# Sums of W with a on GpSimd, x(1) loaded behind W, and the order of the first groups in a graph attention layer

**Trace summary.** The page is one execution under the profiler, slowest core; times in us unless marked ns, Lnnn a source line. Parts: engine busy times, 40 slices in busy tenths (PEclk is TensorE's granted clock), DMA queues, the critical chain, the costliest instruction groups (busy, mean ns, idle before and its releaser), DMA issues.

```text
span 1496.2 us, 25761 instructions
## 1 busy us (share of the span) xinstructions
PE 1477.8 (99%) x6603; PEld 1224.6 (82%) x6603; DVE 1413.3 (94%) x1950; ACT 1363.4 (91%) x1899; POOL 1308.0 (87%) x568
## 2 busy tenths in 40 slices
PE   6999999999999999999999999999999999999998
PEld 5878888888888888888888888888888888888887
DVE  7879999999999999999999999999999999999996
ACT  7979989899889998899988998899988999889985
POOL 2569988899988999899998999889998999989995
PEclk9999999999999999999999999999999999999999
DMA  9367666565855577555765558556775557655682
GB/s 321 121 255 259 236 246 249 199 207 199 210 198 196 198 208 211 188 201 205 200 204 203 202 198 214 191 196 198 209 210 194 202 204 198 209 187 197 200 219 87
DMA packets 119581, 307.83 MB, mean 206 GB/s; under 512 B 34144, under 2 KB 52832, under 8 KB 119408
## 3 DMA queue, kind: packets, MB, share of 16 engines
q1 hardware_dynamic: 90112, 299.65, 57.7%
q0 software_dynamic: 29152, 7.37, 5.8%
q10 hardware_dynamic: 272, 0.26, 0.1%
HBM read 290.46 MB, written 25.20 MB: 211 GB/s over the span
## 4 chain that ended last, share of the span: by engine, by line
PE 98%; DVE 1%; DMA 1%; issue 0%; ACT 0%; DVEq 0%
PE psum L1107 31%; PE psum L1113 31%; PE psum L1109 31%; PE psum L1041 3%; PE psum L1031 1%; DMA x_sb<-x 1%; DVE stats L658 0%; PE psum L1063 0%; PE psum L1175 0%; DVE ring L793 0%; DVE ring L932 0%; DVE r_buf L798 0%; DVE ring L713 0%; PE psum L1149 0%; PE psum L1167 0%
## 5 line engine op out<-in xcount | busy, mean ns | idle before, releaser
L419 POOL TENSOR_TENSOR p_lo<-ring,p_hi 128x1024 fp32r<-128x1024 f32 x512 | 1246.2, 2488 | 124.4 <-ACT p_hi L562 116.6
L1107 PE MATMUL psum<-p_hi,node_hi 128*128 128x512 f32 x2048 | 798.6, 390 | 0.3 <-DVE ring L753 0.3
L1109 PE MATMUL psum<-p_hi,node_lo 128*128 128x512 f32 x2048 | 797.4, 389 | 0.0
L540 ACT ACTIVATE psum<-r_buf,neg_f,f 128x512 f32<-128x512 f32 x1022 | 753.3, 766 | 38.6 <-DVE ring L807 38.0
L807 DVE SCALAR_TENSOR_TENSOR ring<-psum,f,ring 128x512 f32<-128x512 f32 x1022 | 719.4, 746 | 48.6 <-ACT psum L540 36.0
L824 DVE TENSOR_TENSOR psum<-psum,ring 128x1024 f32<-128x1024 f32 x504 | 616.0, 1222 | 0.1
L562 ACT ACTIVATE p_hi<-ring 128x1024 fp32r<-128x1024 f32 x511 | 538.9, 1055 | 63.1 <-PE psum L1113 60.9
L1113 PE MATMUL psum<-p_lo,node_hi 128*128 128x512 f32 x2048 | 552.8, 389 | 1.6 <-POOL p_lo L419 1.6
L1113 PEld LDWEIGHTS psum<-p_lo,node_hi 128*128 128x128 f32 x2048 | 384.7, 188 | 82.0 <-POOL p_lo L419 2.1
L1107 PEld LDWEIGHTS psum<-p_hi,node_hi 128*128 128x128 f32 x2048 | 384.9, 188 | 80.9 <-issue 0.8
L1109 PEld LDWEIGHTS psum<-p_hi,node_lo 128*128 128x128 f32 x2048 | 384.9, 188 | 79.4
(11 more groups left out here) (93 smaller groups left out, 209.2 us busy)
## 6 DMA issues: line engine op xcount, KB each, us to landing
ring<-adj_t SPq DMA_DIRECT2D x256, 1024.0 KB, 4.7
x_sb<-x SPq DMA_DIRECT2D x16, 512.0 KB, 5.7
out<-ring SPq DMA_DIRECT2D x16, 512.0 KB, 3.0
out<-acc POOLq DMA_DIRECT2D x28, 256.0 KB, 4.5
r_buf<-r_rows SPq DMA_DIRECT2D x7, 512.0 KB, 5.5
ring<-x_plus_hw SPq DMA_DIRECT2D x1, 1024.0 KB, 5.2
out<-ring SPq DMA_DIRECT2D x3, 256.0 KB, 2.2
r_buf<-a SPq DMA_DIRECT2D x1, 256.0 KB, 3.8
```

Source lines behind the costliest of these rows:

```text
L419: nc.gpsimd.tensor_tensor(p_lo[:, k % LS, :], ring_f[:, k, :], p_hi[:, k % HS, :].bitcast(F32), ALU.subtract).then_inc(p_lo_ready, 1)
L540: nc.scalar.activation(psum[:, W0 + half, :], r_buf[:, row, half * 512:(half + 1) * 512], ACT.Relu, bias=neg_f1[:, bass.ts(jt, 1)], scale= ...
L1107: nc.tensor.matmul(psum[:, bank, :], node_hi[:, jt, features(bank)], p_hi[:, jt % HS, columns(bank)], start=(jt == 0), stop=False)
L1109: nc.tensor.matmul(psum[:, bank, :], node_lo[:, jt, features(bank)], p_hi[:, jt % HS, columns(bank)], start=False, stop=False)
```

**Old kernel.**

| | before |
|---|---|
| time, median of 3 (lowest to highest) | 1497.96 us (1497.64 to 1498.18) |
| the profiled execution, its own time / its span | 1497.93 us / 1496.2 us |
| granted TensorE clock, mean | 0.999 |
| busy: PE, DVE, ACT, POOL | 99%, 94%, 91%, 87% |
| TensorE busy, 0 to 10 / 10 to 20 / 20 to 30 / 30 to 40 us | 0.99 / 8.02 / 9.35 / 10.00 us |
| the chain that ended last, by engine | PE 98%, DVE 1%, DMA 1% |

**Reference program.**

```python
def reference(x, adj, W, a):                    # x (8192, 256) f32, adj (8192, 8192) int32, a (512, 1)
    node = jnp.maximum(_layernorm(x), 0.0)
    h = node @ W
    s1 = h @ a[:256, 0]
    s2 = h @ a[256:, 0]
    e = jax.nn.leaky_relu(s1[:, None] + s2[None, :], negative_slope=0.01)
    e = jnp.where(adj > 0, e, -9000000000000000.0)
    att = jax.nn.softmax(e, axis=1)
    return x + h + att @ node
```

**Patch.** GpSimd multiplies W with both halves of `a` (four instructions of 256 elements per partition) and adds halves to quarters (512 and 256 elements); VectorE reduces the last 64 to the two columns of `wx`. x(1) is issued right behind W. On VectorE the scales of group g - 1 stand among the statistics of group g from group 1 on, and the first products are taken at other places. On ScalarE `high_node(g)` stands at the end of group g, where `high_node(g + 1)` stood, and the first groups are written out in a new order. TensorE turns both pairs of group 0 before its first product.

```diff
--- before.py
+++ after.py
@@ -254,8 +254,9 @@
             for q in range(NQ):
                 sp.dma_start(wx[q * SQ:(q + 1) * SQ, :, 0:F], w.rearrange("(q k b) n -> q b k n", k=KF, b=SQ)[q])\
                     .then_inc(weights_loaded, 16)
+            load_x(1, 1)
             sp.wait_ge(x_loaded[0], 16)
-            for s in range(1, XS):
+            for s in range(2, XS):
                 load_x(s, s)
             with sp.Fori(1, NI) as i:
                 for s in range(XS):
@@ -382,6 +383,16 @@
                                     pattern=[[-1, P]], channel_multiplier=1).then_inc(ident_ready, 1)
             nc.gpsimd.memset(ones[:, :], 1.0).then_inc(ones_ready, 1)
             nc.gpsimd.memset(ones_r[:, :].bitcast(F32), 1.0).then_inc(ones_ready, 1)
+
+            pool.wait_ge(weights_loaded, 16 * (NQ + 1))
+            for k in range(KF):
+                for s in range(2):
+                    nc.gpsimd.tensor_tensor(products[:, 2 * k + s, :], wx[:, k, 0:F], a_row[:, s, :], ALU.mult)\
+                        .then_inc(wx_ready, 1)
+            for n, part in enumerate((F // 2, F // 4)):
+                pool.wait_ge(wx_ready, KF * 2 + n)
+                nc.gpsimd.tensor_tensor(products[:, :, 0:part], products[:, :, 0:part], products[:, :, part:2 * part],
+                                        ALU.add).then_inc(wx_ready, 1)
 
             def low_node(g, s):
 
@@ -504,8 +515,7 @@
                 copy_turned(g, 1, ahead == 0)
                 if ahead >= 3:
                     root(g + 3, s + 3)
-                if ahead >= 1:
-                    high_node(g + 1, (s + 1) % XS)
+                high_node(g, s)
 
             root(0, 0)
             nodes(0, 0, False)
@@ -513,12 +523,24 @@
             root(1, 1)
             copy_turned(0, 1)
             nodes(1, 1, False)
+            root(2, 2)
             high_node(0, 0)
-            root(2, 2)
+            copy_turned(1, 0)
+            nodes(2, 2, False)
             root(3, 3)
+            copy_turned(1, 1)
             high_node(1, 1)
-            for s in range(1, XS):
-                group(s, s, free=(s + 1 >= XS))
+            copy_turned(2, 0)
+            nodes(3, 3, False)
+            root(4, 4)
+            copy_turned(2, 1)
+            high_node(2, 2)
+            copy_turned(3, 0)
+            root(5, 5)
+            nodes(4, 0)
+            copy_turned(3, 1)
+            root(6, 6)
+            high_node(3, 3)
             with act.Fori(1, NI - 1) as i:
                 for s in range(XS):
                     group(i * XS + s, s)
@@ -716,34 +738,50 @@
             statistics_and_variance(0, 0)
             scales(0, 0)
 
-            dve.wait_ge(weights_loaded, 16 * (NQ + 1))
-            for k in range(KF):
-                for s in range(2):
-                    nc.vector.tensor_tensor_reduce(out=products[:, 2 * k + s, :], in0=wx[:, k, 0:F],
-                                                   in1=a_row[:, s, :], scale=1.0, scalar=0.0, op0=ALU.mult, op1=ALU.add,
-                                                   accum_out=wx[:, k, F + s:F + s + 1]).then_inc(wx_ready, 1)
-            statistics_and_variance(1, 1)
-            scales(1, 1)
-            statistics_and_variance(2, 2)
-            statistics_and_variance(3, 3)
-            scales(2, 2)
+            def statistics_among_scales(g, s, loaded, later=0):
+
+                dve.wait_ge(x_loaded[s], loaded)
+                for k in range(G):
+                    last = statistics(g, k)
+                    if k == G - 1:
+                        last.then_inc(stats_done, 1)
+                    if k >= later:
+                        scale_step(g - 1, (s + 3) % XS, k - later)
+                for n in range(G - later, 5):
+                    if n == 2 and g == 3:
+                        take_h(0, 0, 0)
+                    scale_step(g - 1, (s + 3) % XS, n)
 
             def group(g, s, stored=None, loaded=None, ahead=4):
 
 
                 take_h(g, s, 0, stored)
                 if ahead >= 4:
-                    dve.wait_ge(x_loaded[s], loaded)
-                    for k in range(G):
-                        last = statistics(g + 4, k)
-                        if k == G - 1:
-                            last.then_inc(stats_done, 1)
-                        scale_step(g + 3, (s + 3) % XS, k)
-                    scale_step(g + 3, (s + 3) % XS, G)
+                    statistics_among_scales(g + 4, s, loaded)
                     variance(g + 4, s)
                 elif ahead == 3:
                     scales(g + 3, (s + 3) % XS)
                 take_h(g, s, 1)
+
+            dve.wait_ge(x_loaded[1], 16)
+            for k in range(G):
+                last = statistics(1, k)
+            last.then_inc(stats_done, 1)
+            variance(1, 1)
+            dve.wait_ge(wx_ready, KF * 2 + 2)
+            nc.vector.tensor_reduce(wx[:, :, F:FD], products[:, :, 0:F // 4].rearrange("p (k s) f -> p k s f", s=2), AX_X,
+                                    ALU.add).then_inc(wx_ready, 1)
+            statistics_among_scales(2, 2, 16)
+            variance(2, 2)
+            statistics_among_scales(3, 3, 16, later=2)
+            variance(3, 3)
+            take_h(0, 0, 1)
+            statistics_among_scales(4, 0, 32, later=2)
+            take_h(1, 1, 0)
+            variance(4, 0)
+            take_h(1, 1, 1)
+            statistics_among_scales(5, 1, 32, later=2)
+            variance(5, 1)
 
             def take_last_h(pair):
 
@@ -755,7 +793,7 @@
                                         x_sb[:, T - G + PG * pair:T - G + PG * (pair + 1), :],
                                         ALU.add).then_inc(h_used, 1)
 
-            for s in range(XS):
+            for s in range(2, XS):
                 group(s, s, loaded=32)
             with dve.Fori(1, NI - 1) as i:
                 for s in range(XS):
@@ -1042,15 +1080,19 @@
                                             wx[:, kf, :], start=(kf == 0), stop=(kf == KF - 1))
                 last.then_inc(h_ready, 1)
 
-            turn_pair(0, 0, 0)
-            pe.wait_ge(wx_ready, KF * 2)
+            for pair in range(PG):
+                turn_pair(0, 0, pair)
+            pe.wait_ge(wx_ready, KF * 2 + 3)
+            for pair in range(PG):
+                product(0, pair)
+            turn_pair(1, 1, 0)
             with pe.Fori(0, NI - 1) as i:
-                for s in range(XS):
-                    turn_pair(i * XS + s, s, 1)
+                for s in range(1, XS + 1):
+                    turn_pair(i * XS + s, s % XS, 1)
                     product(i * XS + s, 0)
                     turn_pair(i * XS + s + 1, (s + 1) % XS, 0)
                     product(i * XS + s, 1)
-            for s in range(XS - 1):
+            for s in range(1, XS - 1):
                 g = (NI - 1) * XS + s
                 turn_pair(g, s, 1)
                 product(g, 0)
```

**Estimate beforehand.** TensorE was taken to bound the stage from 24.5 us on, so only an earlier product of group 2 could help. 1497.96 - 1.3 gave about 1496.7 us, range 1495.2 to 1498.0.

**Outcome.** Change in run time: +0.19%.

| | before | after |
|---|---|---|
| time, median of 20 (lowest to highest) | 1498.24 us (1497.41 to 1499.37) | 1500.97 us (1500.16 to 1501.88) |
| ratio, with 95% interval | | 1.0019 [1.0013, 1.0025] |
| span of the profiled execution | 1496.2 us | 1498.9 us |
| first product of the second stage starts (PE, L1107 / L1149) | 89.03 us | 89.38 us |
| ScalarE's last store: issue starts / takes | 1492.70 / 0.44 us | 1493.19 / 2.56 us |

What follows compares the result with a forecast made beforehand.

Steps and rivals of the forecast that it cites:

- the 0.2% that had a chance of 0.89: Whole kernel: time within 0.2% (3.0 us) of before, chance 0.89; faster by more 0.08, slower 0.03.
- All that follows should shift by as much.: From group 2's product at 24.52 us on: TensorE bounds the stage, so everything later moves by what that product gains.
- GpSimd's sums: Start of the kernel: W lands about 7.0 us, then GpSimd's products and adds take 4.2 us, with waits about 4.4.
- VectorE's reduction: Start of the kernel, behind GpSimd's sums: VectorE's small reduction ends near 11.8 us.
- Group 0's first product: Start, TensorE: moves from 10.81 to about 11.9 us, with its second pair following at once.
- Group 1's normalization: Start, behind VectorE's reduction: begins near 13.8 us instead of 13.21.
- group 1's product: Start, TensorE, after ScalarE's normalization, rounding and copy: begins near 17.8 us instead of 19.17.
- group 2's product: Start, TensorE, after copies at about 20.7 and 22.3 us: begins near 23.0 us instead of 24.52.
- The remaining gain: After group 2's product: ScalarE, about 4.1 us a group, gives back a little while TensorE catches up, leaving 1.3 us.
- the rounding of the last group: Before the first exponentials: it moves behind its copy into ScalarE's wait and should cost nothing.
- The strongest way to the other side: Start: GpSimd's sums 2 us longer, VectorE and group 1 held up, 0.5 us slower, 1498.5 us; chance of slower 0.03.

**Why the prediction was wrong.**

The forecast was 1.3 us faster, 1496.7 us, and within 1498.0 us at the highest; the measurement was 1500.97 us against 1498.24 us, 2.7 us slower. The ratio, 1.0019, lies within the 0.2% that had a chance of 0.89, but on the other side and by a cause that the forecast didn't have, which is luck.

**The main cause is at the other end of the kernel from the change.** ScalarE's last store, a line that the change doesn't touch, took 2.56 us to issue where it had taken 0.44 us, and landed 4.8 us after its issue began where it had been 2.5 us. The change shortened ScalarE's program from 1998 to 1994 instructions, and with that a boundary between two fetched pieces of the program, each 128 instructions, moved from an activation onto the store. With four idle square roots added at ScalarE's start and nothing else altered, the issue took 0.44 us again and the kernel 1498.74 us, 2.2 us less. With 124 instructions that only wait added to the unchanged kernel (1994 + 128 = 2122 in all), which brings a boundary onto the store again, the issue there took 2.62 us. Eight kernels were traced: four with 1998 instructions took 0.44 us for this issue, and four with 1994 or 2122 took 2.54 to 2.62 us. On an activation the crossing costs nothing that counts: ScalarE's start on it was about 0.3 us later, and more than a microsecond of waiting followed before its next one that mattered. Each of the four traces with the long issue shows a fetch of the instruction queue within it, and none of the other four does; whether the issue waits for that fetch or for another effect of the crossing the rows don't tell.

The Trainium skill, page "Runtime: NRT & Kernel Launch", section "Instruction fetch mechanics", says that each engine's instructions are streamed in blocks by a DMA queue of its own, and calls the cost of crossing a block boundary "mostly hidden". The trace agrees with the streaming. It doesn't agree for a store that ends the kernel, where 2.1 us were in the open, nor with the size that the page states, 16 KiB: the fetches of queue 14, the one that moves with ScalarE's program, are about 8 KB (24 for 0.20 MB), and a shift of 128 instructions brought the effect back. Another instruction queue of the same trace has fetches of 16 KB (21 for 0.34 MB).

**"All that follows should shift by as much."** This is the step that failed. The prediction took the time from the product of group 2 to the end as fixed, so that what that product gained would come out whole but for 0.2 us. The product did start 0.87 us sooner; but the end had the store's 2.1 us, a term that the sum put at nothing, and the start gave its own gain back: the second stage began 0.35 us later (89.38 us, 89.03 before).

**The first microseconds, point by point.**
- GpSimd's sums were put at 4.4 us and VectorE's reduction at an end near 11.8 us. The sums took 2.60 + 2.07 us and ended at 11.71 us, 0.3 us later than forecast, and the reduction ended at 12.34 us. What was missing is that VectorE's small instructions beside GpSimd's adds were stretched: two of six took 0.55 and 0.61 us where the others took 0.16, and with the sums back on VectorE all six took 0.16 or 0.17. So VectorE reached the reduction only at 11.93 us, 0.22 us behind the sums. Timeline of VectorE in the kernel after:

```profile
10.39 0.55 DVE L684 TENSOR_TENSOR nrm<-stats 128x4 f32<-128x4 f32 x1
...
11.12 0.61 DVE L688 SCALAR_TENSOR_TENSOR nrm<-nrm 128x4 f32<-128x4 f32 x1
...
11.93 0.41 DVE L772 TENSOR_REDUCE wx<-early_p_lo 128x4 f32<-128x256 f32 x1
```

- Group 0's first product started at 12.39 us and not at 11.9. With the sums put back on VectorE it started at 11.00 us and the second stage began 0.89 us sooner (one run). With four square roots more in both, the kernel took 1497.18 us with the sums on VectorE and 1498.74 us with them on GpSimd, 11 runs each. Moving them to GpSimd was a loss by itself, not the gain that 1.4 us less work for VectorE suggests.
- Group 1's normalization started at 14.14 us, not 13.8; group 1's product at 18.83 us, not 17.8, as TensorE itself was at group 0's two products and at turning group 1 until 18.6 us; group 2's product at 23.65 us, not 23.0. The direction was right, 0.87 us sooner than before, and the size about half of the 1.5 us that stood there.
- The remaining gain was said to shrink only a little, by ScalarE's pace. It was VectorE that ended it. It takes group 2's second product from PSUM at 30.51 us (29.68 before), behind the statistics and scales of two later groups, and TensorE needs those PSUM banks for the second product of group 3: that one waited 0.71 us for VectorE and started at 31.34 us, 31.07 before. VectorE in the kernel before, then after:

```profile
29.68 0.68 DVE L713 TENSOR_TENSOR ring<-psum,x_sb 128x512 f32<-128x512 f32 x1
```

```profile
30.51 0.68 DVE L735 TENSOR_TENSOR ring<-psum,x_sb 128x512 f32<-128x512 f32 x1
```

From 9 to 32 us VectorE also waits 1.0 us for ScalarE's square roots, which the new order puts behind longer work, against 0.3 us before. The waits of VectorE there in the kernel after (us in total, times, longest):

```profile
DVE stats L680 <- DMA x_sb<-x: 1.1, 1, 1.1
DVE psum L705 <- ACT std L489: 1.0, 2, 0.6
```

TensorE's wait of 0.71 us was there with the sums on either engine, so it comes from the order and not from the sums; no run put VectorE's order back alone.
- That the rounding of the last group would cost nothing was right: it ran from 82.31 to 83.36 us, and the first exponential still waited 0.51 us for VectorE behind it.
- The strongest way to the other side had GpSimd's sums 2 us longer than estimated and the kernel 0.5 us slower. The sums were 0.3 us longer, and the start lost 0.35 us even so; by that alone the time would have been near 1498.6 us, outside the range already. But this rival had nothing of the end.

In sum: 0.35 us from the start, 0.14 us of drift up to the store (it was issued 0.49 us later), 2.12 us from its issue, 2.6 of the 2.7 us. With the issue back at 0.44 us the changed kernel was 0.5 us slower than the kernel before (ratio 1.0004 [0.9995, 1.0013], which doesn't exclude no change). With the sums back on VectorE and four instructions added the kernel takes 1497.18 us, 1.1 us under the kernel before (ratio 0.9994 [0.9984, 1.0003], which doesn't exclude no change either); what the reordering is worth once both losses are gone is between nothing and about the 1.3 us that was forecast, and stays open.

**What to carry to other kernels.**

When a change far from the end moves the end, compare the last ten microseconds of the two timelines, queue rows included, before explaining anything by the change's own place; and compare the lengths of the engines' programs. Where a store or load is the last thing on the path, find out where the instruction boundary falls by adding a few idle instructions to its engine: here 2 us came and went with four instructions. A reordering across engines is one unit: ScalarE's part of this one alone cost the start 2.75 us, and all but ScalarE's part cost it 2.83 us.

**What the runs showed of the hardware.**

- A DMA issue on ScalarE took 0.44 us (four kernels) or 2.54 to 2.62 us (four kernels) by the store's place in the engine's program; with 128 instructions more it was the same place again.
- TensorE's first 258-column instructions took about 640 ns each and later ones about 380 ns, while the granted clock read 1.00 throughout. How long that lasted differed between kernels with nearly the same start: the 16 instructions of group 0 took 5.32 us after the change and 6.19 us with four square roots more on ScalarE, so single traces of the start differ by up to 0.9 us for no reason that they show. It is more than the start's net 0.35 us, whose sign is therefore less sure than the store's part.
- From 92 to 98 us the mean granted clock was 0.72 in the kernels before and after, and 1.00 with the four square roots. In the first two it stood at 0.50 (1.2 of 2.4 GHz) for about 3 us of this stretch, from 93 us before and from 94 us after; TensorE had just waited 1.6 us for GpSimd's `p_lo` in all three kernels. It made little of the time: against the kernel before, the kernel with the square roots lagged by 1.20 us at the second stage's first product and by 1.08 us at the last store. A window of the kernel after at half the clock, then 92 to 98 us of the kernel after and of the one with the square roots (us, busy of PE, PEld, DVE, ACT, POOL, granted clock, DMA share, GB/s):

```profile
95.00:96.00 1.00, 1.00 (x4) 0.76 (x3) 1.00 (x2) 0.34 (x1) 1.00 (x1) 0.50 1.05 349
```

```profile
92.00:98.00 6.00, 5.35 (x15) 3.98 (x16) 6.00 (x9) 4.84 (x6) 2.63 (x2) 0.72 0.30 96
```

```profile
92.00:98.00 6.00, 4.31 (x17) 2.96 (x18) 5.96 (x8) 4.73 (x8) 3.50 (x2) 1.00 0.27 94
```

- Beside GpSimd's adds of 512 and 256 elements two of VectorE's six instructions of 4 elements took 0.55 and 0.61 us instead of 0.16 us; with these adds gone all six took 0.16 or 0.17 us.
